# Token rows of a mixture of experts: scattered into per-expert DRAM regions while they are made, against gathered afterwards

**Profiler page.** How to read it: one execution, slowest core, us unless ns; L and a number is a source line. 1 busy time by engine, 2 the same in 40 slices (tenths; PEclk the granted TensorE clock), 3 DMA queues, 4 the chain that set the end, 5 groups by cost and what they waited for, 6 DMA issues and landing times. The chain is left out here.

```text
span 475.6 us, 7710 instructions
## 1 busy us (share of the span) xinstructions
PE 374.2 (79%) x2262; PEld 311.2 (65%) x2262; DVE 348.1 (73%) x743; ACT 211.8 (45%) x356; POOL 192.2 (40%) x203
## 2 busy tenths in 40 slices
PE   0999898223299999999999999998169949878762
PEld 0788787122178888877788888887145538868651
DVE  5799997699457777776777767776299834687883
ACT  3556551000034444333333444344046635799972
POOL 4000000066566777776777667644400016012121
PEclk9997987555579999999999999999559976799995
DMA  6477691000142323332223232311399500022545
GB/s 217 134 226 245 220 322 57 0 0 0 56 124 68 98 71 102 99 101 86 90 93 97 78 95 90 91 47 54 124 349 360 184 0 1 0 46 45 89 57 121
DMA packets 38456, 51.53 MB, mean 108 GB/s; under 512 B 5423, under 2 KB 31923, under 8 KB 38291
## 3 DMA queue, kind: packets, MB, share of 16 engines
q0 software_dynamic: 10512, 21.38, 17.1%
q1 hardware_dynamic: 23682, 25.48, 16.4%
q10 hardware_dynamic: 4224, 4.19, 2.9%
HBM read 30.57 MB, written 21.36 MB: 109 GB/s over the span
## 5 line engine op out<-in xcount | busy, mean ns | idle before, releaser
L572 POOL DMA_INDIRECT y_rows<-outs,slot_dst x71 | 73.8, 1040 | 44.0 <-ACT outs L681 22.4
L552 POOL DMA_INDIRECT rows<-u_rows,slot_src x71 | 71.2, 1003 | 27.2 <-issue 19.2
L903 PE MATMUL gu_banks<-gu_hi,rowT_hi 128*128 x142 | 60.3, 424 | 1.7 <-DVE rowT_lo L1302 1.7
L1309 DVE TENSOR_TENSOR gu_sum<-gu_banks,gu_bias 128x512 f32<-128x512 f32 x71 | 48.7, 687 | 16.1 <-PE gu_banks L903 4.9
L903 PE MATMUL gu_banks<-gu_hi,rowT_lo 128*128 x142 | 57.2, 402 | 0.0
L903 PE MATMUL gu_banks<-gu_lo,rowT_hi 128*128 x142 | 57.1, 402 | 0.0
L538 POOL TENSOR_TENSOR flow<-flow,tile_no 128x568 bf16<-128x568 bf16 x8 | 16.4, 2048 | 94.9 <-DVE flow L1263 94.9
L1302 DVE TENSOR_TENSOR rowT_lo<-bank,rowT_hi 128x512 fp32r<-128x512 f32 (+1 forms) x37 | 24.8, 670 | 38.9 <-ACT rowT_hi L663 38.9
L668 ACT ACTIVATE gelu<-gate 128x512 f32<-128x512 f32 (+1 forms) x37 | 22.8, 616 | 49.1 <-DVE gate L1317 49.1
L663 ACT ACTIVATE rowT_hi<-bank 128x512 fp32r<-128x512 f32 (+1 forms) x37 | 20.9, 564 | 45.8 <-PE bank L894 45.8
L673 ACT ACTIVATE actT_hi<-bank 128x512 fp32r<-128x512 f32 (+1 forms) x37 | 21.5, 582 | 42.9 <-PE bank L931 42.9
(11 more groups left out here) (299 smaller groups left out, 1023.3 us busy)
## 6 DMA issues: line engine op xcount, KB each, us to landing
picks<-y_rows SPq DMA_DIRECT2D x16, 512.0 KB, 8.3
X<-in_x SPq DMA_DIRECT2D x8, 512.0 KB, 6.1
raw_gu<-in_L_ffn_gate_up_proj SPq DMA_DIRECT2D x8, 512.0 KB, 4.4
u_rows<-flow ACTq DMA_DIRECT2D x8, 512.0 KB, 4.5
out<-X SPq DMA_DIRECT2D x7, 512.0 KB, 7.8
out<-ffn_sum POOLq DMA_DIRECT2D x7, 512.0 KB, 5.7
raw_dn<-in_L_ffn_down_proj SPq DMA_DIRECT2D x8, 256.0 KB, 5.2
gu_bias<-_L_ffn_gate_up_proj_bias SPq DMA_DIRECT2D x1, 2048.0 KB, 8.6
```

Of the source, the lines that this page charges most:

```text
L552: pool.indirect_dma_start(out=rows[:, s, :], out_offset=None, in_=u_rows, in_offset=bass.IndirectOffsetOnAxis(ap=slot_src[:, n:n + 1], axi ...
L572: pool.indirect_dma_start(out=y_rows, out_offset=bass.IndirectOffsetOnAxis(ap=slot_dst[:, m:m + 1], axis=0), in_=outs[:, m % UNROLL, :], i ...
L903: mm = pe.matmul(acc, left[:, cols], right[:, ds(expert), part, :].rearrange("p e f -> p (e f)"), start=(not begun and part == 0 and left ...
L1309: dve.tensor_tensor(gu_sum[:, :, i * I:(i + 1) * I].unsqueeze(1), gu_banks[:, 2 * (g % 2) + i].rearrange("p (o two i) -> p o two i", o=1, ...
```

**Old kernel.**

| what | us |
|---|---|
| median of three runs | 475.04 |
| profiled execution, its own time | 477.7 |
| its span | 475.6 |
| TensorE matmul busy | 374.2 (79%) |
| VectorE busy | 348.1 (73%) |
| ScalarE busy | 211.8 (45%) |
| GpSimd busy | 192.2 (40%) |

**Task.**

```python
u = zX*lap_x(x) + zY*lap_y(x) + zR*x*(1-x)           # a flow term per token, T = 4096 tokens
logits = u @ router_weight                           # 8 experts
w, idx = softmax(top_k(logits, 2))                   # two experts per token
gu = u @ gate_up_proj[e] + gate_up_proj_bias[e]      # gate and up interleaved, 512 columns
act = (clip(up,-7,7) + 1) * min(gate,7) * sigmoid(1.702*min(gate,7))
x = x + sum over the two experts of w * (act @ down_proj[e] + down_proj_bias[e])
p = masked softmax of tanh(x @ W1 + b1) @ v          # mask by the batch's kind: before, after, all but self
pooled = (p @ x) / count
x = x + fp8_gemm(pooled, kernel) + bias              # rounded to fp8, 256 x 256
```

**Patch.** Every token's row is written to DRAM already sorted. While the flow stage runs, running counts per expert give each (token, choice) pair of a batch its slot in its expert's region, and GpSimd scatters the row of u there twice, once for each choice, 64 indirect DMAs of 128 rows in all. A row now carries 16 more floats: its token's number and its first choice. Four buffers hold u instead of two. Rows that pad an expert's last block are stored beforehand with a token number that lies out of bounds. In the expert loop a block is a plain load of 128 consecutive rows, issued by SyncE, and VectorE makes the block's destinations from the two extra columns. Results of a token's two choices lie next to each other in y_rows, and are loaded by halves of a batch. Weights are loaded straight into the tile of their low part, more of them ahead, and stay interleaved; the bias addition reads gate and up from PSUM with a stride of two. Five of the eight weights are split within or just after the flow stage, three later. In the expert loop VectorE makes the activation's low part before the second bias addition of a pair, where it came after it. The core of the diff:

```diff
+    FS = 4
+    W = H + 16
+    TOKEN, CHOICE = H, H + 1
+    CAP = T + P
+    NOWHERE = float(2 * 2 * T)
...
-    u_rows = nc.dram_tensor("u_rows", [T, H], F32).ap()
+    regions = nc.dram_tensor("regions", [E * CAP + P, W], F32).ap()
     y_rows = nc.dram_tensor("y_rows", [2 * T, H], F32).ap()
-    u_v = u_rows.rearrange("(b t p) h -> b p t h", p=P, t=TB)
-    y_v = y_rows.rearrange("(c b t p) h -> c b p t h", p=P, t=TB, b=B)
+    y_v = y_rows.rearrange("(b t p c) h -> b p t c h", p=P, t=TB, c=2)
...
+            def load_w(e):
+                wait_count(sp, hi_ready, e - 3)
+                sp.dma_start(gu_lo[:, e].bitcast(F32), gate_up_v[e]).then_inc(w_loaded[e % 4], 16)
+                sp.dma_start(dn_lo[:, e].bitcast(F32), down_v[e]).then_inc(w_loaded[e % 4], 16)
+
...
+            sp.wait_ge(matrix_ready, 3)
+            sp.dma_start(regions[E * CAP:E * CAP + P, :], pad_row[:]).then_inc(pads_stored, 16)
+            sp.wait_ge(addresses_ready, 1)
+            for e in range(E):
+                at = sp.value_load(pads_at[0:1, e:e + 1], min_val=0, max_val=E * CAP - P)
+                sp.dma_start(regions[ds(at, P), :], pad_row[:]).then_inc(pads_stored, 16)
+            sp.wait_ge(addresses_ready, 2)
+            for s in range(FS):
+                sp.wait_ge(scattered[s], 16 * 2 * TB * (B // FS))
+            sp.wait_ge(pads_stored, 16 * (E + 1))
+
+            def load_rows(n):
+                row = sp.value_load(block_row[0:1, n:n + 1], min_val=0, max_val=E * CAP)
+                if n >= UNROLL:
+                    sp.wait_ge(rowT_psum, step_of[n - UNROLL] + 1)
+                    sp.wait_ge(dst_ready, n - UNROLL + 1)
+                sp.dma_start(rows[:, n % UNROLL, :], regions[ds(row, P), :]).then_inc(rows_loaded[n % UNROLL], 16)
+
+            for n in range(UNROLL):
+                load_rows(n)
...
+            for n in range(UNROLL, NB):
+                load_rows(n)
...
             def load_y(n):
                 s = n % YR
-                for c, used in enumerate((mix_step, mixed)):
-                    wait_count(sp, used, n - YR + 1)
-                    sp.dma_start(picks[:, s, c],
-                                 y_v[c, ds(n)].rearrange("b p t h -> (b p) t h")).then_inc(y_loaded[c][s], 16)
+                for h in range(2):
+                    own = slice(h * HALF, (h + 1) * HALF)
+                    if n >= YR:
+                        sp.wait_ge((mix_step, mixed)[h], (3 * (n - YR) + 2, n - YR + 1)[h])
+                    sp.dma_start(picks[:, s, own], y_v[n][:, own]).then_inc(y_loaded[h][s], 16)
...
-            for g in range(GROUPS):
-                pool.wait_ge(is_b_ready, 2 * g + 1)
-                wait_count(pool, turned, g - 1)
-                pool.tensor_tensor(is_b_of[:, g % 2, :, 1, :], is_b[:, g % 2],
-                                   tile_no[:, g * GT:(g + 1) * GT].unsqueeze(2).broadcast_to([P, GT, NB]),
-                                   ALU.mult).then_inc(is_b_tile, 1)
-
-
-            pool.wait_ge(slots_ready, 2)
-            for s in range(2):
-                pool.wait_ge(u_kept[s], 16 * (B // 2))
-            AHEAD = 14
-            for n in range(NB + AHEAD):
-                if n < NB:
-                    s = n % UNROLL
-                    if n >= UNROLL:
-                        pool.wait_ge(rowT_psum, step_of[n - UNROLL] + 1)
-                    pool.indirect_dma_start(
-                        out=rows[:, s, :], out_offset=None, in_=u_rows,
-                        in_offset=bass.IndirectOffsetOnAxis(ap=slot_src[:, n:n + 1], axis=0),
-                    ).then_inc(rows_loaded[s], 16)
-                m = n - AHEAD
-                if n == 24:
+            for n in range(B):
+                pool.wait_ge(u_ready, n + 1)
+                pool.wait_ge(slots_set, n + 1)
+                for t in range(TB):
+                    for c in range(2):
+                        pool.indirect_dma_start(
+                            out=regions, out_offset=bass.IndirectOffsetOnAxis(ap=slots[:, n, c, t:t + 1], axis=0),
+                            in_=flow[:, n % FS, t, :], in_offset=None).then_inc(scattered[n % FS], 16)
+
+            for m in range(NB):
+                if m == 10:
...
-                if m >= 0:
-                    pool.wait_ge(outs_ready, step_of[m] + 1)
-                    pool.indirect_dma_start(
-                        out=y_rows, out_offset=bass.IndirectOffsetOnAxis(ap=slot_dst[:, m:m + 1], axis=0),
-                        in_=outs[:, m % UNROLL, :], in_offset=None, bounds_check=2 * T - 1,
-                        oob_is_err=False).then_inc(outs_stored[m % UNROLL], 16)
+                pool.wait_ge(dst_ready, m + 1)
+                pool.wait_ge(outs_ready, step_of[m] + 1)
+                pool.indirect_dma_start(
+                    out=y_rows, out_offset=bass.IndirectOffsetOnAxis(ap=slot_dst[:, m:m + 1], axis=0),
+                    in_=outs[:, m % UNROLL, :], in_offset=None, bounds_check=2 * T - 1,
+                    oob_is_err=False).then_inc(outs_stored[m % UNROLL], 16)
...
             def flow_begun(n, s, k):
-                if not (isinstance(n, int) and n < 2):
-                    a.wait_ge(u_kept[s], 16 * k)
-                    a.wait_ge(uT_psum, 2 * n - 2)
-                a.activation(flow[:, s], X[:, ds(n * TB, TB), 0:H], ACT.Identity, scale=zs[:, ZRN, ds(n)],
+                wait_count(a, scattered[n % FS], 16 * 2 * TB * (n // FS))
+                a.activation(flow[:, n % FS, :, TOKEN], token_f[:, n * TB:(n + 1) * TB], ACT.Copy)
+                a.activation(flow[:, n % FS, :, 0:H], X[:, ds(n * TB, TB), 0:H], ACT.Identity, scale=zs[:, ZRN, ds(n)],
                              bias=zs[:, SLOPE, ds(n)]).then_inc(flow_ready, 1)
 
+            def weights_rounded(e):
+                a.wait_ge(w_loaded[e % 4], 16 * W_DMAS * (e // 4 + 1))
+                a.activation(gu_hi[:, e], gu_lo[:, e].bitcast(F32), ACT.Copy)
+                a.activation(dn_hi[:, e], dn_lo[:, e].bitcast(F32), ACT.Copy).then_inc(hi_ready, 1)
...
-                if (last := earlier(n, s, k, 2, 2)) is not None:
-                    route(*last)
...
+                if n >= 2:
+                    ranks(n - 2)
+                if n >= 1:
+                    u_transposed(n - 1)
...
+            def ranks(n):
+                pe.wait_ge(so_far_ready, n + 1)
+                pe.matmul(rank_bank[n % 2], above[:], chosen_by[:, n % 2, :, 1:TB + 1], start=True, stop=False)
+                pe.matmul(rank_bank[n % 2], ones_b[:], so_far[:, n % 2, :, 0:TB], start=False, stop=False)
+                pe.matmul(rank_bank[n % 2], ones_b[:], base_b[:], start=False, stop=True).then_inc(ranks_psum, 1)
...
+                if n >= 2:
+                    slots_of(n - 2)
...
-                if (last := earlier(n, s, k, 2, 2)) is not None:
-                    best_two(*last)
...
+                if n >= 1:
+                    best_two(n - 1)
+                if n < EARLY:
+                    split(n)
...
+            def split(e):
+                dve.wait_ge(hi_ready, e + 1)
+                dve.tensor_tensor(gu_lo[:, e], gu_lo[:, e].bitcast(F32), gu_hi[:, e].bitcast(F32), ALU.subtract)
+                dve.tensor_tensor(dn_lo[:, e], dn_lo[:, e].bitcast(F32), dn_hi[:, e].bitcast(F32),
+                                  ALU.subtract).then_inc(w_split, 1)
...
+                then(dve.tensor_copy(top_f[:], best_i[:, :, 0:2]))
+                dve.tensor_copy(flow[:, n % FS, :, CHOICE], top_f[:, :, 0])
+                then(dve.tensor_tensor(pick[:], expert_f[:].unsqueeze(1).unsqueeze(1).broadcast_to([P, 2, TB, E]),
+                                       top_f[:].rearrange("p t c -> p c t").unsqueeze(3).broadcast_to([P, 2, TB, E]),
+                                       ALU.is_equal))
+                dve.wait_ge(carried, n + 1)
+                then(dve.tensor_tensor(chosen_by[:, n % 2, :, 1:TB + 1].rearrange("p e t -> p t e"),
+                                       pick[:, 0], pick[:, 1], ALU.add))
+                dve.tensor_tensor_scan(so_far[:, n % 2].rearrange("p e t -> p (e t)"),
+                                       follow[:].rearrange("p e t -> p (e t)"),
+                                       chosen_by[:, n % 2].rearrange("p e t -> p (e t)"), 0.0, ALU.mult,
+                                       ALU.add).then_inc(so_far_ready, 1)
+                if n + 1 < B:
+                    dve.wait_ge(so_far_ready, n + 1)
+                    dve.tensor_copy(chosen_by[:, (n + 1) % 2, :, 0], so_far[:, n % 2, :, TB]).then_inc(carried, 1)
+
+            def slots_of(n):
+                dve.wait_ge(ranks_psum, n + 1)
+                then(dve.tensor_tensor(placed[:], pick[:],
+                                       rank_bank[n % 2].rearrange("p e t -> p t e").unsqueeze(1).broadcast_to([P, 2, TB, E]),
+                                       ALU.mult))
+                then(dve.tensor_reduce(slots_f[:], placed[:], AX.X, ALU.add))
```

(214 more changed lines are left out.)

135 lines of the change are left out of this document (33 added, 102 removed).

**Effect.** Run time went up by 5.1%.

The changed kernel takes 499.11 us (median of 8; 497.94 to 501.52) against 475.29 us (median of 8): a ratio of 1.0509, 95% interval 1.0489 to 1.0529. It is 5% slower, where 470.5 us was forecast. The profiled execution took 498.62 us, its span 496.9 us.

What follows compares the result with a forecast made beforehand. The prediction took the 64 indirect scatters to bound the seam between flow stage and expert loop, with TensorE filling the loop. Its sum was 475.0 - 4 - 0.5 = 470.5 us, range 463 to 480.

Steps and rivals of the forecast that it cites:

- may win 1 to 2 us: Expert loop: the low part ahead of the second bias may win 1 to 2 us of TensorE's 4.5 us idle time.
- The strongest slower case named: Flow stage: scatters hold the four flow buffers, cost 1.5 us each, end near 130 us, giving 482 us; slower overall 0.25.
- 64 indirect scatters would bound the seam: Flow stage to expert loop: 64 scatters take 83 to 86 us, first at about 34 us, last issued near 119 us.
- The forecast gain of 4 us: Seam before the expert loop: first turn near 123.5 us instead of 127.56 us, a gain of 4 us.
- fewer transfers of GpSimd pay nothing in the expert loop: Expert loop: GpSimd loses half of its transfers, which pays nothing because TensorE is busy nearly all the time.
- feared to take 1 to 2 us back: Expert loop: 71 small destination operations on VectorE, some 0.2 us each, may take back the low part's 1 to 2 us.
- Larger loads of results: Last stage: both choices' rows lying together make loads larger, worth 1 us at the first load, less added waits.

**Why the prediction was wrong.**

The main cause of the slowdown is the small part of the change, the low part of the activation (act) going ahead of a pair's second bias addition on VectorE. It puts the round trip through TensorE and ScalarE (turn act, copy its high part) on VectorE's way to the next pair, where the second bias had covered it. What results is a closed loop, from act to the next act, of 6.19 us a pair, where before the change a pair without other work on VectorE took 5.33 us, at a TensorE that was busy nearly all the time (175.5 of 180 us). With those two lines put back in the changed kernel the time was 481.35 us, 1.0100 of the kernel before, instead of 1.0509; the same two lines swapped in the kernel before, and nothing else, cost it 3.85% (496.55 us against 477.58 us).

- The forecast said that putting the low part ahead of the second bias "may win 1 to 2 us". That is the step that failed. It was judged by TensorE's idle time, 4.5 us of 180, as if the idle time could only shrink. No chain was followed around: with the swap, what VectorE makes next depends on what it has just sent to two other engines. TensorE's idle time in the same 180 us rose to 19.5 us instead, and the expert loop took 19.54 us longer. The strongest slower case named was the scatters' cost (482 us), and the loop was not among the ways named.
- The table work, small operations of VectorE that prepare masks and scales for the last stage, was not in the forecast. Before, steps with table work mostly took 5.8 to 6.2 us and the others 5.3 us; in the closed loop the tables sit in the wait and nearly all steps take 6.2 us. So the loop lost 19.5 us and not 0.86 us times all 34 pairs, 29 us.
- That 64 indirect scatters would bound the seam between flow stage and expert loop was right, down to the first at about 34 us (34.46 us); the list of blocks was complete at 105.92 us and had to wait for them. Their size was off. The last was issued at 122.53 us and not near 119 us: one took 5.02 us under a run of weight splits, while the mean of the others, 1.03 us, was as forecast. The first load was issued 3.3 us after the last scatter, where 2 us had been put, and the first turn came 3.4 us after the load, where 2 us had been put. The forecast gain of 4 us became a loss of 1.7 us.
- That fewer transfers of GpSimd pay nothing in the expert loop held: with GpSimd's half of the transfers gone and the old order on VectorE, the loop took 213.28 us, against 211.55 us before. In the changed kernel GpSimd's work in 180 us fell from 126.0 to 61.0 us while the loop got longer.
- The small operations that make each block's destinations on VectorE, which were feared to take 1 to 2 us back, cost more inside the closed loop: moved behind the pair's act and first bias, they left 491.65 us and a ratio of 1.0291. With the old order they hardly count: the whole loop was then 1.7 us longer than before.
- Larger loads of results were to be worth 1 us: from the first load to the first mixing took 3.99 us before and 3.71 us after, 0.3 us, and the last stage kept its length (136.49 and 136.56 us).

The loop reading has its sharpest test in a run that kept the new order and put ScalarE's copy of the next rows ahead of the gelu. It takes 0.85 us of waiting out of the same loop at another place; the time fell from 499.11 to 473.23 us, 0.9942 of the kernel before. That is below the 481.35 us of the old order, since steps with table work then took about 5.35 us too; the exchange was not run with the old order.

The Trainium skill (Perfetto Trace Analysis, Identifying the Most-Contended Engine) says to find the engine with the highest occupancy and to optimize it first, and to judge TensorE not by its matmuls' busy share but by the share of peak arithmetic that it does and by its weight loads' busy share. In the 180 us of the expert loop TensorE was the fullest by its weight loads too, before (weight loads 150.7 us, VectorE 133.2 us) and after (133.9 and 130.9 us). What decided the time was the order of two operations on VectorE, or of two on ScalarE; what TensorE's idle time waited for showed that, not the shares.

**What to carry to other kernels.**

Before one operation is moved ahead of another in a software-pipelined loop, write down the chain from one pair's operation to the same operation of the next pair, through every engine, and add its links. If the sum exceeds the busiest engine's work per pair, expect the sum as the new period, whatever the idle shares say: here 6.19 us against 5.33 us. An operation whose place in the order seems not to matter may be the cover of a round trip. Where such a loop is closed, a link can be taken out at another point of it, also on an engine that is busy a third of the time, as ScalarE was here (63.9 of 180 us).

**What was not expected of the hardware.**

A GpSimd indirect scatter that takes 0.96 us undisturbed took 5.02 us when VectorE ran six subtractions back to back, both operands of each in SBUF. It started as the second of them began and ended 0.86 us after the last. In each of the four kernels with that run of splits, one scatter took 5.01 or 5.02 us; with the splits spread over the flow steps none took more than 1.87 us. The Trainium skill (SBUF — State Buffer, Who interferes with whom) says that a VectorE instruction with two SBUF inputs contends with a GpSimd instruction that reads SBUF. This trace agrees, the scatter having its row numbers in SBUF, though no run put the operands elsewhere. The same section of the Trainium skill says that a probe showed no stall of a DMA under a tensor_tensor, the operation of these subtractions; here the 5.02 us show one, and the measurement decides.

It goes the other way as well. With the order swapped in the kernel before, the clip of 128x512, 0.43 us by itself, took 0.70 to 0.73 us when it started 0.53 to 0.56 us into a transfer of GpSimd, and still 0.43 us when it started up to 0.52 us into one. In a closed loop the two engines can keep such a phase: 22 of the 34 pairs of that run paid it.
